# Edge stages of a graph layer on one core: twelve buffers of gathered rows, spare rows for empty edge places, one logit table, zero rows written at the start

### What does this kernel compute?

```python
def gatv2(x, src, dst, Ws, bs, Wd, bd, attn):
    H, D = attn.shape
    fs = (x @ Ws + bs).reshape(-1, H, D)
    fd = (x @ Wd + bd).reshape(-1, H, D)
    e = jax.nn.leaky_relu(fs[src] + fd[dst], 0.2)
    logits = jnp.einsum('ehd,hd->eh', e, attn)
    m = jax.ops.segment_max(logits, dst, num_segments=N)
    ex = jnp.exp(logits - m[dst])
    denom = jax.ops.segment_sum(ex, dst, num_segments=N)
    alpha = ex / denom[dst]
    out = jax.ops.segment_sum(alpha[:, :, None] * fs[src], dst, num_segments=N)
    return jax.nn.elu(out)
h = gatv2(x, src, dst, W1s, b1s, W1d, b1d, attn1).reshape(N, DIM)   # 8 heads
h = layer_norm(h + x, ln1_w, ln1_b)
out = gatv2(h, src, dst, Wos, bos, Wod, bod, attno).reshape(N, DIM) # 1 head
```

### Which lines change?

The gathered rows get twelve buffers instead of eight. In the second stage a scatter comes ten tiles after its gather, in the first still six. The chunks of target numbers hold 8 tiles instead of 16 and move to another buffer. An empty place gathers row p of its partition p, not row 0, and scatters to a spare row of its own behind the table (128 spare rows instead of one). The second stage has one table, so the second fill, the second load and the maximum go. The zero rows come from a buffer that is zero from the start, and their 25 writes are issued before the first edge stage.

```diff
-EU = 8
-CH = 16
+EU = 12
+CH = 8
...
-        logits8 = nc.dram_tensor("logits8", [N * N + 1, 8], F32, kind="Internal").ap()
-        logits1 = nc.dram_tensor("logits1", [N * N + 1, 1], F32, kind="Internal").ap()
-        other1 = nc.dram_tensor("other1", [N * N + 1, 1], F32, kind="Internal").ap()
-        tables1 = [logits1, other1]
+        logits8 = nc.dram_tensor("logits8", [N * N + P, 8], F32, kind="Internal").ap()
+        logits1 = nc.dram_tensor("logits1", [N * N + P, 1], F32, kind="Internal").ap()
...
-        spread_ids = [WB[:, (EU + 1) * GW + 2 * P + 1024 * b:(EU + 1) * GW + 2 * P + 1024 * (b + 1)].bitcast(F16)
-                      for b in range(2)]
+        spread_ids = [PTz[:, CH * P // 2 * b:CH * P // 2 * (b + 1)].bitcast(F16) for b in range(2)]
...
-        ltile1 = WB[0:R, 0:2 * T * N].rearrange("p (k t n) -> p k t n", k=2, t=T)
-        blank = WB[:, 10752:12288]
+        ltile1 = WB[0:R, 0:T * N].rearrange("p (t n) -> p t n", t=T)
+        blank = NEG[:, :, :].rearrange("p t n -> p (t n)")[:, 0:D * 2]
...
-                for table in tables1:
-                    flat1 = table[0:N * N].rearrange("(p b) h -> p (b h)", p=R)
-                    for a, b in ((0, SPLIT), (SPLIT, R)):
-                        sp.dma_start(flat1[a:b], C[a:b].rearrange("p t n -> p (t n)")).then_inc(s_zeroed, 16)
+                flat1 = logits1[0:N * N].rearrange("(p b) h -> p (b h)", p=R)
+                for a, b in ((0, SPLIT), (SPLIT, R)):
+                    sp.dma_start(flat1[a:b], C[a:b].rearrange("p t n -> p (t n)")).then_inc(s_zeroed, 16)
...
-                    for k, table in enumerate(tables1):
+                    for k in range(2):
                         sp.wait_ge(s_alt[k], 16 * ((ES + 1 - k) // 2))
-                        tiles = table[0:N * N].rearrange("(t p n) h -> p t (n h)", t=T, p=R)
-                        in_two(lambda a, b: ltile1[a:b, k], lambda a, b: tiles[a:b], s_lt[1])
+                    tiles = logits1[0:N * N].rearrange("(t p n) h -> p t (n h)", t=T, p=R)
+                    in_two(lambda a, b: ltile1[a:b], lambda a, b: tiles[a:b], s_lt[1])
...
-            LAG = 6
+            AHEAD = (6, EU - 2)
...
-                    table, done = tables1[i % 2], s_alt[i % 2]
+                    table, done = logits1, s_alt[i % 2]
...
-                for i in range(ES + LAG):
+                ahead = AHEAD[g]
+                for i in range(ES + ahead):
                     if i < ES:
                         gathers(i)
-                    if g == 0 and i == LAG:
+                    if g == 0 and i == ahead:
                         pool.wait_ge(s_zeroed, LOGITS0)
-                    if i >= LAG:
-                        scatter(i - LAG, g)
+                    if i >= ahead:
+                        scatter(i - ahead, g)
...
-            edges(0)
-            pool.wait_ge(s_blank, 1)
+            pool.wait_ge(s_wl[1], 16)
...
-            per = -(-len(blanks) // T)
-            for t in range(T):
-                root(1, t)
-                for flat, a in blanks[per * t:per * (t + 1)]:
-                    pool.dma_start(flat[a], blank).then_inc(s_zslots, 16)
+            for flat, a in blanks:
+                pool.dma_start(flat[a], blank).then_inc(s_zslots, 16)
+            edges(0)
+            rsqrt(1)
             edges(1)
...
+                dve.tensor_scalar(no_edge[:, 0:1], node[:], float(N * N + N + 1), None, ALU.add)
+                dve.tensor_scalar(no_edge[:, 1:2], node[:], 1.0, None, ALU.add)
...
-                dve.tensor_scalar(pad, idf[:, 1, :], 0.0, float(N * N + N + 1), ALU.is_lt, ALU.mult)
-                dve.tensor_scalar(inside, idf[:, 0, :], 0.0, None, ALU.max)
+                dve.tensor_scalar(pad, idf[:, 1, :], 0.0, no_edge[:, 0:1], ALU.is_lt, ALU.mult)
+                dve.tensor_scalar(inside, idf[:, 0, :], 0.0, no_edge[:, 1:2], ALU.is_lt, ALU.mult)
...
+                dve.tensor_tensor(inside, inside, idf[:, 0, :], ALU.add)
...
-                    wait(dve, s_alt[u % 2], 16 * (i // 2 - 3))
+                    wait(dve, s_alt[i % 2], 16 * ((i - EU) // 2 + 1))
...
-                            dve.wait_ge(s_lt[1], 32 * 4)
-                            link(dve.tensor_tensor(w, ltile1[:, 0, t, :], ltile1[:, 1, t, :], ALU.max))
-                            src = w
+                            dve.wait_ge(s_lt[1], 32 * 3)
+                            src = ltile1[:, t, :]
```

More of the change, by code:

```diff
@@ L39 @@
 NU = 8 + (2 * N - 8) // TU
-LOGITS0 = 16 * 2 * 10
+LOGITS0 = 16 * 2 * 9
 SLOTS0 = 16 * (2 * NU + 1)
@@ L170, in build @@
         node = sb("node", [P, 1])
+        no_edge = sb("no_edge", [P, 2])
         idT = sb("idT", [P, 2, P], F16)
@@ L324, in build @@
         s_zeroed = sem("logit_tables_zeroed")
-        s_blank = sem("blank_rows_ready")
         s_zslots = sem("slot_tables_zeroed")
@@ L353, in build @@
         s_sc = [sem(f"edge_logits_scattered{k}") for k in range(2)]
-        s_alt = [sem(f"edge_logits_in_table{k}") for k in range(2)]
+        s_alt = [sem(f"second_edge_logits_scattered{k}") for k in range(2)]
         s_lt = [sem(f"logit_tile_loaded{u}") for u in range(2)]
@@ L602, in _ @@
             sp.wait_ge(s_left, 1)
-            sp.wait_ge(s_gat[2], 32 * ((ES - 2 + EU - 1) // EU) + 32)
+            sp.wait_ge(s_gat[T - 1], 32 * ((ES - T + 1 + EU - 1) // EU) + 32)
             linear_weights(4)
@@ L1599, in sorted_edges @@
                 link(dve.tensor_scalar(idf[:, 1, :], PS[:, 0, 0:ES], 1.0, None, ALU.subtract))
-                dve.tensor_scalar(pad, idf[:, 1, :], 0.0, float(N * N + N + 1), ALU.is_lt, ALU.mult)
-                dve.tensor_scalar(inside, idf[:, 0, :], 0.0, None, ALU.max)
+                dve.tensor_scalar(pad, idf[:, 1, :], 0.0, no_edge[:, 0:1], ALU.is_lt, ALU.mult)
+                dve.tensor_scalar(inside, idf[:, 0, :], 0.0, no_edge[:, 1:2], ALU.is_lt, ALU.mult)
                 link(dve.scalar_tensor_tensor(out=keyf, in0=idf[:, 1, :], scalar=float(N), in1=idf[:, 0, :],
                                               op0=ALU.mult, op1=ALU.add))
+                dve.tensor_tensor(inside, inside, idf[:, 0, :], ALU.add)
+                link(dve.tensor_tensor(keyf, keyf, pad, ALU.add))
                 dve.tensor_copy(source, inside)
-                link(dve.tensor_tensor(keyf, keyf, pad, ALU.add))
                 dve.tensor_copy(key[:], keyf)
@@ L1621, in counts_out @@
                 dve.wait_ge(s_zeroed, LOGITS0)
+                dve.wait_ge(s_zslots, SLOTS0)
                 dve.tensor_copy(C[0:R, :, 0:512], PS[0:R, 0:T, :])
@@ L1691, in finish @@
                     dve.wait_ge(s_hd, i + 1)
-                    wait(dve, s_sc[i % 2], 16 * (i // 2 - 3))
+                    wait(dve, s_sc[i % 2], 16 * ((i - EU) // 2 + 1))
                     dve.scalar_tensor_tensor(out=lgr[:, u, :], in0=dots[:, u, :], scalar=0.8, in1=tails[i % 4],
@@ L1715, in first_edges @@
                 mask_start()
-                dve.memset(blank, 0.0).then_inc(s_blank, 1)
                 mask_end(0)
```

### What does the profiler show before the change?

The page is one execution under the profiler, slowest core; times in us unless marked ns, Lnnn a source line. Parts: engine busy times, 40 slices in busy tenths (PEclk is TensorE's granted clock), DMA queues, the critical chain, the costliest instruction groups (busy, mean ns, idle before and its releaser), DMA issues.

```text
span 3557.8 us, 39429 instructions
## 1 busy us (share of the span) xinstructions
PE 2729.2 (77%) x12450; PEld 1955.5 (55%) x12450; DVE 2161.5 (61%) x5020; ACT 1354.3 (38%) x2276; POOL 723.2 (20%) x756
## 2 busy tenths in 40 slices
PE   6877777667756661669899998848885788887998
PEld 3422222454323220458788998835753454656998
DVE  7788888882434441668776877746845334666332
ACT  5855555550222320136555655522711110424110
POOL 1066666220667762110000000020000000000000
PEclk9999999878878876769999999978886889997999
DMA  9154555454566562057665656550000011000220
GB/s 285 61 141 137 145 143 139 126 197 179 155 135 158 162 137 71 1 189 253 212 211 204 229 175 221 206 169 0 1 14 12 31 41 67 1 14 28 107 80 22
DMA packets 96029, 432.01 MB, mean 121 GB/s; under 512 B 27119, under 2 KB 27375, under 8 KB 90495
## 3 DMA queue, kind: packets, MB, share of 16 engines
q1 hardware_dynamic: 50498, 266.56, 22.7%
q0 software_dynamic: 45296, 162.38, 16.5%
HBM read 376.84 MB, written 52.00 MB: 121 GB/s over the span
## 4 chain that ended last, share of the span: by engine, by line
PE 56%; DVE 14%; issue 9%; DMA 8%; ACT 7%; POOL 5%; SPq 0%; ACTq 0%; POOLq 0%; DVEq 0%
PE PS L854 10%; PE PS L1104 7%; PE PS L901 6%; PE PS L998 6%; PE PS L1013 5%; PE PS L804 4%; POOL WB L666 3%; PE PS L1000 3%; PE PS L801 3%; PE PS L1016 2%; DMA logits<-lgr,key 2%; PE PS L887 2%; DMA WB<-src_rows,idx 2%; ACT PS L1244 2%; DVE w1s L2049 1%
## 5 line engine op out<-in xcount | busy, mean ns | idle before, releaser
L822 PE MATMUL PS<-O,WB 125*128 x644 | 294.2, 598 | 158.6 <-ACT PS L1261 143.5
L998 PE MATMUL PS<-urowsT,w1s 128*128 128x384 f32 (+4 forms) x1164 | 360.4, 378 | 70.0 <-issue 49.0
L854 PE MATMUL PS<-WB,XT 128*125 128x384 f32 (+1 forms) x1120 | 384.7, 506 | 36.6 <-DMA WB<-in_L_gnn_Wos 26.3
L666 POOL DMA_INDIRECT WB<-src_rows,idx x322 | 313.3, 973 | 334.0 <-DVE idf L1607 127.5
L1013 PE MATMUL PS<-hid,w2s 128*128 128x384 f32 (+3 forms) x1152 | 325.6, 356 | 0.5 <-DVE hid L2072 0.5
L854 PEld LDWEIGHTS PS<-WB,XT 128*125 128x125 f32 x1120 | 212.9, 191 | 200.9 <-issue 35.1
L822 PEld LDWEIGHTS PS<-O,WB 125*128 125x128 f32 x644 | 134.5, 228 | 318.2 <-issue 286.0
L901 PE MATMUL PS<-F,PT 125*125 125x96 f32 (+3 forms) x1500 | 295.2, 350 | 18.2 <-ACT PT L1295 8.2
L1727 DVE SCALAR_TENSOR_TENSOR WB<-PS,WB 128x776 f32<-128x776 f32 x161 | 155.7, 967 | 251.7 <-PE PS L822 251.0
L1000 PE MATMUL PS<-urowsT,w1s 128*128 128x192 f32 (+4 forms) x1164 | 299.2, 257 | 0.0
L1261 ACT COPY PS<-WB 128x776 f32<-128x776 f32 x161 | 130.3, 809 | 431.9 <-DMA WB<-src_rows,idx 314.0
(11 more groups left out here) (329 smaller groups left out, 4956.6 us busy)
## 6 DMA issues: line engine op xcount, KB each, us to landing
XN<-in_L_ffn_w SPq DMA_DIRECT2D x98, 769.0 KB, 4.4
PB<-in_L_ffn_w SPq DMA_DIRECT2D x97, 768.0 KB, 5.6
logits<-NEG SPq DMA_DIRECT2D x8, 1367.2 KB
WB<-logits SPq DMA_DIRECT2D x5, 2187.5 KB
WB<-targets SPq DMA_DIRECT2D x20, 512.0 KB, 4.6
slot_rows<-WB POOLq DMA_DIRECT2D x13, 768.0 KB, 11.8
slot_outs<-WB POOLq DMA_DIRECT2D x12, 768.0 KB, 35.7
C<-in_L_ffn_expert_w SPq DMA_DIRECT2D x8, 1152.0 KB, 5.4
```

What stands on the lines that cost most here:

```text
L666: pool.indirect_dma_start(out=gs[u], out_offset=None, in_=src_rows, in_offset=bass.IndirectOffsetOnAxis(ap=source[:, i:i + 1], axis=0)).th ...
L822: mm = pe.matmul(zw[i % 4][:, half, :], ohT[i % 2], O[0:R, bass.ds(c, 1), half * (GW // 2):(half + 1) * (GW // 2)] .rearrange("p o n -> p ...
L854: mm = pe.matmul(PS[0:R, 4 + g % 4, 0:hw], XT[:, k, t * R:(t + 1) * R], w[:, k, half * hw:(half + 1) * hw], start=(k == 0), stop=(k == kc ...
L998: pe.matmul(both(q % 2, columns), w1s[:, g % 2, 0, w:w + P], urowsT2[:, :, k * TU:k * TU + columns], start=k == 0, stop=False)
```

### What were the times without the change?

| | |
|---|---|
| median of 3 runs | 3553.72 us (3550.57 to 3560.58) |
| profiled execution | 3559.63 us, span 3557.8 us |
| mean granted TensorE clock | 0.882 |
| busy share of the span | TensorE 77%, VectorE 61%, ScalarE 38%, GpSimd 20% |
| gathers of both stages | 322, GpSimd 970 ns each (median), 3.9 us from issue to landing (median) |
| zero rows of the expert layer | 25 writes of 768 KB |

### Faster or slower?

New time over old: 0.9749, so faster.

The changed kernel takes 3466.01 us (median of 8 runs, 3458.06 to 3472.74) against 3554.28 us before (median of 8 runs, 3543.43 to 3561.27): a ratio of 0.9749, 95% interval 0.9734 to 0.9765, or 88 us faster. The forecast was 3452 us, between 3425 and 3490.

A forecast was written before the change was run, and what follows sets the result against it. GpSimd was taken to pace the second edge stage, 2.57 us per gather, 414 us for 161 tiles. Gains of 88 + 9 + 7 - 2, about 102 us, gave 3452 us, range 3425 to 3490.

The forecast's parts named there:

- spare rows of their own should leave about 418 us: Second edge stage: own spare rows and ten gathers ahead cut 507 us to about 418, some 88 us gained.
- the way to the other side: Neighbouring 4-byte spare rows collide like one address, zero writes delay the first gather over 20 us: about 3565 us; slower 0.02.
- Ten tiles ahead: Second edge stage: gathers ten ahead, with the spare rows, leave about 418 us; no separate size given.
- Wos, a weight matrix of the second attention layer, without the zero rows beside it: Load of Wos, 21.33 us beside the zero rows, should take about 12 without them: 9 us gained.
- One table: Loading one table instead of two saves about half of 15.51 us: 7 us, and the maximum under 1 us.
- The early zero writes: Before the first gather: 19.7 MB of zero writes meet idle queues, end by about 150 us; 0 to 5 us lost.
- second term: The load of Wos without the zero rows beside it: 9 us gained.
- first term: Second edge stage with spare rows and ten gathers ahead: some 88 us gained.

### Why was the prediction right, but for one step and one omission?

**The main cause of the 88 us: scatters of empty places no longer write to one 4-byte address.** In the second edge stage GpSimd issues a gather and a scatter per tile, 2.57 us a pair in either kernel, and a scatter may not start before the one two tiles back has landed. Before, a scatter of empty places sent 128 writes to one 4-byte row, and the last of them, issued 1.27 us behind another, took 19.82 us. From 1390 to 1407 us, while it was outstanding, the transfers were busy 0.00 of the time: the stage waited for the landing and not for bandwidth. With the spare rows as the only edit to the kernel before, it took 3497.73 us against 3550.42; with everything but the spare rows, 3507.7 us. They are worth 53 us alone and 42 us when taken away (45 us by the ratios), about half of the gain. Both edits also move the rows that the empty places gather, but before the change the last nine gathers of the stage, which read row 0 for every empty place, landed 3.8 to 4.2 us after issue, against a median of 3.9 us over all gathers; and moving the scatters' targets apart, with the gathers as they are, took away the waits that were left.

**The step that failed: "spare rows of their own should leave about 418 us" for the stage, 88 us gained.** It took 450.3 us (418.1 us of gathers, 32.2 us of tail), 57 us less than the 507.3 us before. Rows of 4 bytes that lie next to each other still hold each other up, only less: GpSimd waited 6.96 us for such a scatter, against 18.96 us with one address. The prediction named this as the way to the other side and gave it no share in its sum. With the spare rows 512 bytes apart the wait was gone, the stage took 422.0 us, close to the 418 that was forecast, and the kernel 3443.87 us (ratio 0.9701 to before, against 0.9749).

The Trainium skill, "DMA: Bandwidth & Descriptors", section "Specifications", says that transfers under 512 bytes go through a read-modify-write. The slow 4-byte scatters here fit that; that it is the cause no run shows, and the 32-byte rows of the first stage, the last scatter of which landed in 2.10 us, and the 4-byte rows 512 bytes apart (2.2 us) are below that size too and were not slow.

**Ten tiles ahead gain nothing that shows here.** The prediction gave them a share in the 88 us without a number of their own. With six ahead and all else as changed, the time was 3466.48 against 3466.01 us (ratios 0.9768, 0.9749 to 0.9787, and 0.9749, 0.9734 to 0.9765) and the stage 449.2 against 450.3 us; a gain of a few microseconds can't be ruled out by the times, but the stage shows none. That holds with the spare rows in place. With the empty places back on one address and all else as changed, the stage took 493.2 us and not 507.3, and whether the lead had a part in that is not shown. The pace is set by GpSimd's issues, and a stall of the scatters holds up GpSimd itself, so here the lead moved work from the gathers (424.3 to 418.1 us) to the tail (24.9 to 32.2 us) and shortened nothing.

**Wos, a weight matrix of the second attention layer, without the zero rows beside it: forecast 9 us, measured 14.** The load fell by 9.9 us, from 21.33 to 11.43 us. The rest came from SyncE: four parameter loads ahead of it took 0.43 to 0.52 us each to issue and not 1.26 to 1.55 us. With the zero rows put back between the stages both long times came back and the second stage began 10.2 us later.

**One table: forecast 7 us and under 1 us for the maximum, measured 9.5 us** from the last landing to the first matrix product of the softmax (21.5 to 12.0 us). No run separates the load from the maximum.

**The early zero writes: forecast 0 to 5 us lost, measured 3.3.** The writes ended at about 156 us and not by 150 (the transfers were busy 0.91 of the time from 130 to 140 us, 0.12 from 150 to 160 us and 0.00 from 156 us), still before the first gather at 161.5 us, but the first target numbers arrived later (their load landed at 172.6 us and not 168.9). With the writes put back the stage ran as early as before.

**The omission: 14 us behind the expert layer.** The change also holds the next layer's two weight loads (6.3 MB) until the last picked expert rows have landed; the prediction did not price it. Released earlier, they run beside the last picked rows, which then land after 24.34 us and not about 7. With the earlier release put back, the trace lost 14.4 us at that place and the median rose to 3476.49 us, in an interval that overlaps. It was luck that this unpriced gain and the larger second term made up for most of the 31 us by which the first term was too large; without the unpriced gain the kernel would have taken about 3480 us, by an estimate from the 14.4 us of that trace. In the profiled executions the sum came out 6 us short of the forecast gain of 102 us (96), in the medians 14 us (88). Some 3.5 us in the expert layer have no cause shown.

### What carries over to other kernels?

Give masked or padding elements of a scatter targets of their own, and not next to each other where the rows are as small as here: a scatter of 128 such 4-byte rows landed 7.8 us after its issue began where they were neighbours, and about 2 us where they were 512 bytes apart. Before deepening a prefetch, look which engine issues it: where the issues themselves set the pace, as here with the spare rows, a longer lead only moves work to the tail. A large load whose result is needed late should be released after the small transfers that are needed first, even if its buffer is free earlier.

### What was not expected of the hardware?

- Many writes to one row were slow here only where the row was small: 128 rows of 4 bytes to one address took 19.82 us, and the last scatter of the first stage, with 32-byte rows, 2.10 us.
- Such a scatter shows in no busy share: while the last one was outstanding, the transfers were busy 0.00 of the time from 1390 to 1407 us.
- Spreading these 4-byte rows over 512 bytes was not enough (the last scatter landed 7.8 us after its issue began); 512 bytes from row to row was. Distances between were not tried.
- SyncE took longer to issue a load while the zero rows were being written: 1.26 to 1.55 us each for four parameter loads, 0.43 to 0.52 us without the zero rows.
